# Graph attention kernel: the last layer's bias added to the residual rows one loop earlier, into a buffer of its own

## What was changed

The bias addition leaves `attend` of the third loop. The second loop gets a new VectorE step, `with_bias`, which adds `bias[2]` to the finished rows `node_e` and writes them to `node_hb`, a buffer of two tiles; the store to `hin_tab` reads `node_hb` and waits for it, where it read `node_e` before. The step stands in each turn of the second loop after the first of the turn's four accumulator additions (`add(g, c, 0, ...)`), and once more after the loop and in the block that finishes the last tiles. ScalarE's `elu_exp` of the second loop now waits for the transposes and the biased copy of the turn before, where it waited for the store; the wait for the store is in `with_bias`. Four small buffers of the prologue move into `node_z` to make room.

```diff
+        node_hb = [soft_buf(P, D), sb("node_hb1", [P, D])[:, :]]
...
             def out_store(sp, n, tiles):
-                sp.wait_ge(s["fin_out"], n + 1)
-                for m in range(PAIRS):
-                    sp.dma_start(tile_rows(hin_tab if mid else out, tiles[m]), node_e[:, m, :]).then_inc(s["fin_stored"], 16)
+                if mid:
+                    sp.wait_ge(s["fin_hb"], PAIRS * n + PAIRS)
+                else:
+                    sp.wait_ge(s["fin_out"], n + 1)
+                for m in range(PAIRS):
+                    if mid:
+                        sp.dma_start(tile_rows(hin_tab, tiles[m]), node_hb[m]).then_inc(s["fin_stored"], 16)
+                    else:
+                        sp.dma_start(tile_rows(out, tiles[m]), node_e[:, m, :]).then_inc(s["fin_stored"], 16)
...
                 dve.wait_ge(s["fin_hin"], 16 * PAIRS * n + 16 * PAIRS)
-                if final:
-                    V.tensor_tensor(node_in[:, :, :], node_in[:, :, :],
-                                    bias[2][:, :].unsqueeze(1).broadcast_to([P, PAIRS, D]), ALU.add).then_inc(s["fin_res"], 1)
                 dve.wait_ge(s["fin_div"], PAIRS * n + PAIRS)
-                if final:
-                    dve.wait_ge(s["fin_res"], n + 1)
                 V.tensor_tensor(node_a, node_a, node_in[:, :, :], ALU.add).then_inc(s["fin_a"], 1)
...
             def elu_exp(act, n, first=False):
                 act.wait_ge(s["fin_a"], n + 1)
-                if not first:
+                if not first and mid:
+                    act.wait_ge(s["fin_t"], n)
+                    act.wait_ge(s["fin_hb"], PAIRS * n)
+                elif not first:
                     act.wait_ge(s["fin_stored"], 16 * PAIRS * n)
...
+            def with_bias(dve, n, first=False):
+                V = nc.vector
+                dve.wait_ge(s["fin_out"], n + 1)
+                if not first:
+                    dve.wait_ge(s["fin_stored"], 16 * PAIRS * n)
+                for m in range(PAIRS):
+                    V.tensor_tensor(node_hb[m], node_e[:, m, :], bias[2][:, :], ALU.add).then_inc(s["fin_hb"], 1)
...
                             add(g, c, 0, base[0], first)
+                            if mid and not start:
+                                with_bias(dve, g.n + (c - 1), first and c == 1)
                             if more:
                                 local_maxima(g1, c1)
...
                         if gat:
                             elu_out(dve, NCH - 1)
+                        if mid:
+                            with_bias(dve, NCH - 1)
...
                         elu_out(dve, 0)
+                        with_bias(dve, 0, True)
```

More of the change, by code:

```diff
@@ L224, in gnn_kernel @@
         node_e = wz[0][:, :, 0:D]
+        flat_z = node_z[:, :, :].rearrange("p a c -> p (a c)")
+        stats = flat_z[:, 0:6 * GROUP].rearrange("p (t c) -> p t c", c=6)
+        mvg = flat_z[:, 6 * GROUP:8 * GROUP].rearrange("p (t c) -> p t c", c=2)
+        rstd = flat_z[:, 8 * GROUP:9 * GROUP]
+        nbias = flat_z[:, 9 * GROUP:10 * GROUP]
         node_inv = sb("node_inv", [P, PAIRS * HEADS])
@@ L729, in aggregate @@
                 sm("tables", SLOTS)
-                for n in ("fin_hin", "fin_xin", "fin_den", "fin_inv", "fin_div", "fin_zero", "fin_res", "fin_a", "fin_neg",
+                for n in ("fin_hin", "fin_xin", "fin_den", "fin_inv", "fin_div", "fin_zero", "fin_hb", "fin_a", "fin_neg",
                           "fin_exp", "fin_elu", "fin_out", "fin_stored", "fin_t", "fin_c", "fin_mm", "fin_zc", "fin_zout"):
```

## The program it belongs to

```python
def _gat_layer(x, W, al, ar, b, src, dst):
    z = (x @ W).reshape(n, HEADS, ODIM)
    el = jnp.sum(z * al, axis=-1)
    er = jnp.sum(z * ar, axis=-1)
    e = jax.nn.leaky_relu(el[src] + er[dst], negative_slope=NEG_SLOPE)
    e_max = jax.ops.segment_max(e, dst, num_segments=n)
    ex = jnp.exp(e - e_max[dst])
    denom = jax.ops.segment_sum(ex, dst, num_segments=n)
    alpha = ex / denom[dst]
    out = jax.ops.segment_sum(z[src] * alpha[:, :, None], dst, num_segments=n)
    out = jax.nn.elu(out + x.reshape(n, HEADS, ODIM) + b.reshape(HEADS, ODIM))
    return out.reshape(n, HID)

h = jnp.maximum(_layernorm(x, axis=-1), 0.0)
x = x + _L0_gnn_ref(h, W_neigh, W_self, b_self, src, dst)      # mean aggregation
h = jnp.maximum(_layernorm(x, axis=-1), 0.0)
x = x + gat(gat(h, W0, ..., b0), W1, ..., b1)
```

## Baseline

| | |
|---|---|
| median of 3 executions | 6300.75 us (6293.42 to 6307.73) |
| profiled execution: its own time | 6300.09 us |
| profiled execution: span of the trace | 6298.3 us |
| mean granted TensorE clock, share of full speed | 0.916 |

### One profiled run, no edit

One profiled execution on the slowest core, in us unless ns is written; L12 is line 12 of the kernel. 1 busy time (PEld: TensorE's weight loads), 2 busy tenths in 40 slices (PEclk: granted clock), 3 DMA queues, 4 the chain that ended last, 5 costly groups with the idle time before them and its releaser, 6 DMA issues. The chain is left out here.

```text
span 6298.3 us, 118926 instructions
## 1 busy us (share of the span) xinstructions
PE 4924.7 (78%) x24993; PEld 3830.7 (61%) x24993; DVE 4259.9 (68%) x12482; ACT 3874.5 (62%) x10738; POOL 4529.8 (72%) x4712
## 2 busy tenths in 40 slices
PE   1677777777777688888888888867888888888886
PEld 0566666665666466666666666655656666666664
DVE  6344444444444378888888877857888888888887
ACT  4555555555555367777777777756666666666664
POOL 0777777777777477777777777747777777777774
PEclk9888888888888799999999999988999999999998
DMA  7566666666665455555555555535555555555554
GB/s 222 167 177 179 177 178 176 177 177 179 177 177 176 122 141 148 150 150 150 149 148 149 150 150 148 147 103 143 147 145 148 144 148 149 144 149 148 144 147 114
DMA packets 656586, 977.95 MB, mean 155 GB/s; under 512 B 174316, under 2 KB 505707, under 8 KB 655757
## 3 DMA queue, kind: packets, MB, share of 16 engines
q0 software_dynamic: 225072, 627.70, 37.9%
q1 hardware_dynamic: 431270, 347.99, 17.6%
HBM read 786.14 MB, written 189.07 MB: 155 GB/s over the span
## 5 line engine op out<-in xcount | busy, mean ns | idle before, releaser
L1165 POOL DMA_INDIRECT slots<-z_tab,rec x3126 | 3035.7, 971 | 997.6 <-issue 940.5
L1338 PE MATMUL pair<-slots,onehot 128*128 128x260 f32 (+1 forms) x9408 | 2674.1, 427 | 605.0 <-DMA slots<-h_tab,rec 557.2
L1338 PEld LDWEIGHTS pair<-slots,onehot 128*128 128x128 f32 x9408 | 1851.3, 208 | 1002.1 <-issue 733.3
L1198 ACT ACTIVATE onehot<-lanes,rec 128x128 f32<-128x128 f32 x4704 | 1496.2, 390 | 1347.7 <-PE pair L1338 1336.2
L1165 POOL DMA_INDIRECT slots<-h_tab,rec x1563 | 1490.7, 954 | 629.8 <-issue 471.0
L1522 DVE SCALAR_TENSOR_TENSOR acc<-pair,rec,acc 128x260 f32 (+1 forms) x2352 | 1030.3, 478 | 667.8 <-PE pair L1338 630.2
L1629 DVE TENSOR_TENSOR slots<-slots,ps_w 128x1040 f32<-128x1040 f32 x784 | 941.5, 1222 | 94.9 <-PE ps_w L1415 83.0
L1386 PE MATMUL ps_x<-w_self_neigh,er_x 128*64 128x128 f32 x6272 | 842.8, 284 | 81.2 <-ACT w_self_neigh L1210 81.2
L1201 ACT ACTIVATE onehot<-onehot,one_c 128x512 f32<-128x512 f32 x1176 | 848.6, 722 | 38.2
L1386 PEld LDWEIGHTS ps_x<-w_self_neigh,er_x 128*64 128x64 f32 x6272 | 697.8, 141 | 201.1 <-ACT w_self_neigh L1210 156.7
L1371 PE MATMUL ps_d<-ident,onehot 128*128 128x128 f32 x1568 | 261.7, 293 | 161.2 <-ACT onehot L1201 160.9
(11 more groups left out here) (223 smaller groups left out, 5440.5 us busy)
## 6 DMA issues: line engine op xcount, KB each, us to landing
z_tab<-node_z SPq DMA_DIRECT2D x396, 132.0 KB
node_in<-hin_tab SPq DMA_DIRECT2D x398, 128.0 KB
slots<-z_tab,rec POOLq DMA_INDIRECT x3126
node_lhs<-x_tab SPq DMA_DIRECT2D x200, 128.0 KB
out<-wz SPq DMA_DIRECT2D x199, 128.0 KB
node_in<-x_tab SPq DMA_DIRECT2D x198, 128.0 KB
x_tab<-node_in SPq DMA_DIRECT2D x198, 128.0 KB
hin_tab<-er_x SPq DMA_DIRECT2D x198, 128.0 KB
```

Source lines behind the costliest of these rows:

```text
L1165: pool.indirect_dma_start(slots[:, k, t, 0:width], None, table, bass.IndirectOffsetOnAxis(ap=rec[:, c, t:t + 1], axis=0),).then_inc(s["row ...
L1198: nc.scalar.activation(onehot[:, b, t, :], lanes[:, :], ACT.Abs, bias=rec_f[:, c, col:col + 1]).then_inc(s["wz0"], 1)
L1338: last = T.matmul(banks[(QUADS * c + q) % BANKS][:, 0:cols_in], onehot[:, b, t, :], slots[:, k, q * QT + t, 0:cols_in], start=(t == 0), st ...
```

## Timing with the edit

The kernel needs nearly the same time, 0.24% less.

The changed kernel takes 6286.07 us (median of 12 executions, 6279.81 to 6293.4), the kernel before 6300.48 us on the same chip (12 executions, 6293.39 to 6307.73). The ratio is 0.9976 with a 95% interval of 0.9969 to 0.9984: faster by 0.24%, 14 us. The profiled execution has a span of 6291.6 us.

What follows compares the result with a forecast made beforehand. GpSimd's gathers were taken to bound both attention loops, so VectorE's moved additions were off the path; the drains (-2.5 and +3 us) and gather stretching, returned and paid alike, summed to about 0: 6301 us, range 6278 to 6326.

Steps and rivals of the forecast that it cites:

- The bound: Both attention loops: GpSimd's gathers set the pace, 16 per turn, about 20.2 us in the second and 20.5 us in the third.
- The new additions fill VectorE's idle time in the second loop: Second loop, before the scan waiting for TensorE in 70 turns: two half-width additions, about 0.76 us together, fill idle time.
- Gathers that additions on SBUF lengthen: Third loop: several SBUF additions may cost 24 us; the change returns perhaps half there and pays as much in the second.
- The drains: Behind each loop's last gather: fewer additions in the third, some -2.5 us; as many more in the second, +3 us.
- The strongest case for slower: Second loop: additions stretch gathers or delay scans 0.3 us every turn, third gives nothing back: 29 us, 6330 us; slower 0.24.

## Afterwards

### Why the prediction was wrong

The prediction said 6301 us and no change; the kernel became 14 us faster, 6286.07 us against 6300.48 (ratio 0.9976, interval 0.9969 to 0.9984). The measured time lies inside the stated range, but the sum behind the forecast had one wrong step.

The main cause, first. GpSimd issues the gathers (indirect DMAs) back to back, and they set the pace of the loop. A gather is called held here when it lasts longer than the undisturbed 0.947 us because VectorE was running an operation with both operands in SBUF as it came up. In the third loop the bias addition stood in front of the residual addition and pushed it 0.6 us later, into the instant at which GpSimd's next gather comes up. The residual addition then held that gather until it ended, in 75 of its 100 turns for 20.5 us; with the bias addition gone it does so in 15 turns for 4.8 us, and the bias addition's own holds (19, 5.2 us) are gone too. Part of these 21 us went to other operations: the addition of the `x1_tab` rows held 35 gathers for 7.7 us before and 49 for 14.4 us after. All holds of the third loop together fell from 48.9 to 36.5 us in the two profiles.

Two kernels show that the removal is the cause. The removal alone, with nothing added to the second loop, took 16 us off (ratio 0.9974, interval 0.9964 to 0.9985). The changed kernel with an addition of the same size put back in the old place took 6321.78 us against 6316.68 for the kernel before on that chip (ratio 1.0007, interval 0.9998 to 1.0016).

Point by point:

- **The bound: right.** The prediction had GpSimd's gathers, issued back to back, bound both loops. After the change GpSimd still idles only 0.30 us before each gather (in the second loop 441.6 us over 1449), and 7.9 us in 1900 for a free slot. An operation of 0.68 us on VectorE that holds nothing (one operand from PSUM, behind the residual addition) left the change's gain as it was, ratio 0.9979.
- **The new additions fill VectorE's idle time in the second loop: right.** The scan behind them waited 2.1 us for TensorE in 70 turns and now waits 1.1 us in 75.
- **Gathers that additions on SBUF lengthen: the mechanism right, the balance wrong.** The prediction ascribed 24 us of the third loop to VectorE's additions on SBUF, gave about half (12 us) back, and let the second loop pay as much, so that the two cancelled. This is the step that failed. The third loop gave back about what was said or more: its gathers took 11.3 us less in the two profiles (1528.8 to 1517.5 us), and 17 us less in the profile of the removal alone (1511.6 us). The second loop paid nothing that can be measured: 1511.9 us of gathers with its additions and 1511.6 us without, on the same chip. The additions held 16 gathers there for 2.1 us, but the zeroing copies of that loop held fewer than without them (23 for 2.0 us, against 41 for 3.7 us). The same amount of addition was given the same price in either loop; what counts is at which instant it runs, and which additions it moves.
- **The drains: right in size.** Predicted were 2.5 us less behind the last gather and 3 us more between the loops; the profiles show 4.2 us less (57.7 to 53.5) and 2.0 us more (66.7 to 68.7). One profile of each is too few to tell these from the scatter.

The phase, that is when the gathers come up relative to VectorE's operations, can be worked out from the traces. The release is the end of the operation that held a gather. A held gather ends about 0.82 us after the release; the next one is issued 0.30 us later, and the following ones each 1.25 us after that. An undisturbed gather takes 0.947 us, so a gather is held about 0.13 us after its start (an estimate: 0.947 - 0.82). The gathers therefore come up 1.25, 2.5, 3.75 us after each release (0.82 + 0.30 + 0.13, then steps of 1.25), and an addition of 0.69 us that covers one of these instants makes the next hold. Counted in the third loop, by the operation that made the last hold and the time from its end to the start of the addition (medians; "ELU, first op" is VectorE's first step of the ELU, "PSUM addition in front" a kernel with an addition of the same length, one operand in PSUM, in the bias addition's old place, and "SBUF addition behind" one with an addition on SBUF right behind the residual addition; "held" counts the turns in which the addition then held a gather):

```
addition looked at                       released by    start after   held
residual, kernel before                  division       1.05 us       34 of 34
residual, PSUM addition in front         division       1.04 us       28 of 28
residual, after the change               division       0.44 us        0 of 41
SBUF addition behind the residual one    division       1.05 us       41 of 41
residual, kernel before                  ELU, first op  3.21 us       33 of 33
residual, PSUM addition in front         ELU, first op  3.16 us       31 of 33
residual, after the change               ELU, first op  2.57 us        0 of 26
SBUF addition behind the residual one    ELU, first op  3.18 us       25 of 28
residual, after the change               x1_tab rows    2.06 us       13 of 17
```

From 1.05 to 1.74 us after the release the addition covers 1.25; from 0.44 to 1.13 it does not. From 3.21 to 3.90 it covers 3.75; from 2.57 to 3.26 it covers none. The last row covers 2.5 and is most of the 15 holds left after the change. A hold by one operation thus sets the phase for those that follow: the 0.6 us by which the residual addition came later made it a nearly sure hit after these releases, whatever the front operation read. Two additions of half the width behind the first accumulator addition of the turn held 29 gathers of the third loop for 5.3 us (ratio 0.9984); an addition right behind the residual addition held 79 for 21.7 us (ratio 0.9996), because there it took over the bad phase.

That the operands' place matters, not the length of the operation, shows in both attention loops of the kernel before. Of 742 gathers that came up (0.13 us after their start, by the estimate above) while VectorE multiplied slots with weights from PSUM (1.22 us each) none was held, and none of 595 during the accumulator additions, which read PSUM. Of 114 during the residual addition 95 were held, and the other 19 came up within its first 0.17 us. The Trainium skill, "SBUF — State Buffer", section "Who interferes with whom", says that a VectorE instruction with two SBUF inputs contends with a GpSimd instruction that reads SBUF, and one with at most one SBUF input, outside the two-port modes, does not. These counts agree, for a gather that takes its row numbers from SBUF. The same section infers that a two-input addition does not hold descriptor generation up; here the indirect gathers were held, 95 of 114, but which part of a gather waits, its reading of the row numbers or another, was not tried.

The strongest case for slower, that the second loop's additions stretch gathers in every turn and the third gives nothing back, did not come: it named 29 us, and with the second loop's additions and the third loop's addition put back the kernel was 5 us above the kernel before, not clear of noise (ratio 1.0007, interval 0.9998 to 1.0016).

### What to carry to other kernels

Where back-to-back indirect DMAs of GpSimd set the pace, list VectorE's operations with both operands in SBUF and set the long gathers beside them: a gather that is longer than the others and ends a constant time behind such an operation (here 0.82 us) was probably held by it. The cost is not the operation's length but whether it runs when the next gather comes up, so look also at what it moves behind it, and at what the release does to the phase. Give such work one operand in PSUM, or put it where the traces show few holds; in this kernel 0.68 us more of VectorE in each turn of the third loop cost nothing when it held no gather and moved no other holding operation (ratio 0.9979, where the change alone had 0.9976).

### What the hardware showed that was not expected

- Holds were almost deterministic although GpSimd and VectorE run their own instruction streams: each hold sets the gathers' phase anew relative to VectorE, so that the same addition held a gather in 34 of 34 turns at one distance from the release and in 0 of 41 turns 0.6 us earlier.
- Reading one operand of the put-back addition from PSUM instead of SBUF gave back only 9 us (6321.78 to 6312.64 us; ratio to the kernel before 0.9993, interval 0.9984 to 1.0002), since its length alone kept the next addition in the bad phase.
- In the kernel before, the zeroing copies of the second loop (one column of SBUF broadcast over 260 columns) also lengthened the gathers that came up during them, 54 of 54, but only by 0.09 us on average.
